# Reordered ends of the attention stages, masked sums first, and held GpSimd work in an attention and expert kernel

**Profiler page.** The page is one execution under the profiler, slowest core; times in us unless marked ns, Lnnn a source line. Parts: engine busy times, 40 slices in busy tenths (PEclk is TensorE's granted clock), DMA queues, the critical chain, the costliest instruction groups (busy, mean ns, idle before and its releaser), DMA issues. The chain is left out here.

```text
span 557.1 us, 11603 instructions
## 1 busy us (share of the span) xinstructions
PE 452.3 (81%) x3048; PEld 395.1 (71%) x3048; DVE 378.2 (68%) x1501; ACT 338.5 (61%) x934; POOL 288.6 (52%) x329
## 2 busy tenths in 40 slices
PE   1789984959999969998889999989748587776992
PEld 1578874949999956676667777767538477776991
DVE  5789975526767612999998999998957154433561
ACT  1568861047767617999869999978521255444660
POOL 5654440264530055887867888866310744565452
PEclk9989995879999999999979999989756979788897
DMA  8842232132431110011111111110111321122010
GB/s 227 282 148 76 62 93 39 29 86 73 110 83 35 35 43 1 20 29 30 29 29 29 48 41 29 30 30 29 29 38 3 90 63 52 50 62 63 30 34 19
DMA packets 45070, 32.42 MB, mean 58 GB/s; under 512 B 13524, under 2 KB 39508, under 8 KB 45012
## 3 DMA queue, kind: packets, MB, share of 16 engines
q1 hardware_dynamic: 39892, 19.11, 12.3%
q0 software_dynamic: 5120, 12.62, 8.6%
HBM read 19.10 MB, written 12.62 MB: 57 GB/s over the span
## 5 line engine op out<-in xcount | busy, mean ns | idle before, releaser
L643 PE MATMUL bank<-WE,hT 128*128 x624 | 90.6, 292 | 25.0 <-issue 13.2
L643 PEld LDWEIGHTS bank<-WE,hT 128*128 128x128 f32 x624 | 82.2, 205 | 27.4 <-issue 27.4
L428 POOL DMA_INDIRECT big<-rows,gidx x64 | 61.3, 958 | 68.8 <-DVE gidx L1153 28.0
L633 PE MATMUL bank<-X,w 128*128 x624 | 87.7, 286 | 3.6 <-ACT X L837 1.9
L633 PEld LDWEIGHTS bank<-X,w 128*128 128x128 f32 x624 | 80.6, 202 | 6.1 <-issue 6.0
L1182 DVE TENSOR_SCALAR hT<-bank,w 128x128 f32<-128x128 f32 x156 | 47.6, 347 | 54.9 <-issue 25.4
L672 PE MATMUL bank<-xbT,WB 128*128 128x256 f32 x224 | 61.6, 408 | 7.1 <-ACT iq L891 6.5
L837 ACT ACTIVATE X<-bank 128x128 f32<-128x128 f32 x64 | 17.7, 277 | 78.0 <-PE bank L624 48.1
L850 ACT ACTIVATE hT<-bank,w 128x128 f32<-128x128 f32 x156 | 48.4, 364 | 24.0 <-PE bank L633 14.2
L842 ACT ACTIVATE w<-WE 128x644 f32 x78 | 57.3, 735 | 1.6 <-DVE big L1194 1.1
L448 POOL DMA_INDIRECT X<-x,pidx x32 | 31.6, 988 | 44.8 <-DMA x<-big 37.3
(11 more groups left out here) (164 smaller groups left out, 1028.0 us busy)
## 6 DMA issues: line engine op xcount, KB each, us to landing
WE<-w_experts SPq DMA_DIRECT2D x2, 2048.0 KB, 11.9
rows<-xf SPq DMA_DIRECT2D x32, 128.0 KB, 2.1
rows<-X SPq DMA_DIRECT2D x32, 128.0 KB, 2.4
X<-x SPq DMA_DIRECT2D x4, 512.0 KB, 7.6
x<-big SPq DMA_DIRECT2D x32, 64.0 KB, 1.6
big<-rows,gidx POOLq DMA_INDIRECT x64
WB<-w_idx SPq DMA_DIRECT2D x1, 640.0 KB, 5.4
WE<-b SPq DMA_DIRECT2D x1, 512.0 KB, 13.2
```

The source lines that it names most:

```text
L428: pool.indirect_dma_start(xg[:, j, :], None, rows_dram[n], bass.IndirectOffsetOnAxis(ap=gidx[:, j:j + 1], axis=0)).then_inc(f["g"][j % G_R ...
L633: mm = pe.matmul(bank[r + 2 * (k // 2)][:, k % 2 * P:(k % 2 + 1) * P], w1[st.slot(1, 4)][:, k * P:(k + 1) * P], moving, start=True, stop=True)
L643: mm = pe.matmul(bank[4 + r][:, 0:D], hT[r][:, k, :], WE[:, bass.ds(expert[(s - 2) % EXPERTS], 1), W2_AT + k * D:W2_AT + (k + 1) * D].rear ...
```

**Timings so far.**

| what | value |
|---|---|
| time, median of 3 | 558.09 us (556.93 to 558.40) |
| the profiled execution's own time | 558.97 us |
| its span in the trace | 557.1 us |
| busy share over the span: TensorE, VectorE, ScalarE, GpSimd | 81%, 68%, 61%, 52% |
| last router logits of the first attention | copied out at 89.06 us |
| last router logits of the indexed attention; end of the routing behind | copied out at 417.09 us; 433.08 us |
| 230 to 260 us, busy VectorE, TensorE, ScalarE, GpSimd | 29.44, 27.18, 27.84, 25.01 of 30 us |
| 400 to 420 us, busy VectorE, TensorE, granted TensorE clock | 12.79, 9.41 of 20 us, 0.59 |

**Task.**

```python
x = x + attn_a(layernorm(x))       # linear attention: softmax over keys, context 32x32 a head, 4 heads
x = x + ffn(layernorm(x))          # 8 experts, one per row
x = x + attn_b(layernorm(x))       # attention masked by an index
x = x + ffn(layernorm(x))

# attn_b: which keys a query may see
head_scores = relu(einsum('bqhd,bkd->bhqk', iq, ik))        # 4 index heads of 64
index_scores = einsum('bhqk,bqh->bqk', head_scores, iw)     # iw = x @ w_iw.T + b_iw
_, top_idx = top_k(index_scores, 32)
logits = einsum('bqd,bkd->bqk', rope(Q), rope(K)) * scale + where(mask(top_idx), 0, -inf)
out = einsum('bqk,bkd->bqd', softmax(logits), V) @ w_o.T + b_o

# ffn: top-1 routing
logits = xt @ Wr + br
gate, idx = max(softmax(logits)), argmax(softmax(logits))
h1 = relu(einsum('xt,W1[idx]') + b1[idx]);  y = (h1 @ W2[idx] + b2[idx]) * gate
```

**Modification.** It moves work within and between engines. At the end of the first attention, batches 13 and 15 use another PSUM bank for their transposes and router products, the transposes go ahead of the router products, and the differences and exponential of the first 24 tiles go into the loop's last steps. In the indexed attention VectorE masks both halves of the logits first, then adds the third and fourth index heads, then `xf` and the shifts, then selects; the router's differences and choices move a step. The index weights' bias is added by VectorE from a broadcast row, in place of a TensorE product and a ScalarE copy. GpSimd waits for `xf` ahead of its rotation products and ahead of its bias. The counts and places of the unread transposes change. Not shown: the load of the broadcast row in place of two small ones, the counts of that semaphore, and moved definitions.

```diff
@@ -30,7 +30,7 @@
...
-KEEP_ROUTE, KEEP_GATHER = 32, 60
+KEEP_SLOTS, KEEP_ROUTE, KEEP_RANK, KEEP_GATHER, KEEP_STATS = 22, 28, 8, 44, 14
...
@@ -293,6 +293,10 @@
         def tiles(b):
             return bass.ds(b * C, C)
+        def late(b):
+
+            return bank[2] if isinstance(b, int) and b >= B - 3 and b % 2 else bank[6]
+
...
@@ -478,33 +481,35 @@
             for s in range(B + 2):
                 b, r = s, s % 2
                 if b < B:
+                    after(pool, tails[1]["xf"], b - 2)
                     pool.wait_ge(b_["pje"], 8 * b + 7)
                     pool.tensor_tensor(qk[r][:, 0:2, :], qk[r][:, 0:2, :], const("cos").unsqueeze(1).to_broadcast([P, 2, S]),
                                        ALU.mult).then_inc(b_["rp"], 1)
                     pool.tensor_tensor(qk[r][:, 2:4, :], qk[r][:, 2:4, :], const("sin").unsqueeze(1).to_broadcast([P, 2, S]),
                                        ALU.mult).then_inc(b_["rp"], 1)
+                    add_heads(b, r, 0)
                     pool.wait_ge(b_["rp"], 2 * (b + 1))
                     after(pool, b_["S"], C * (b - 1))
                     pool.tensor_tensor(qr[r][:, :, :], qk[r][:, 0:2, :], qk[r][:, 2:4, :], ALU.add).then_inc(b_["qr"], 1)
-                    add_heads(b, r, 0)
                     add_heads(b, r, 1)
                 inverse_std(s)
+                if b + 3 < B:
+                    gather_x(b + 3)
                 if b < B:
+                    after(pool, tails[1]["xf"], b - 1)
                     pool.wait_ge(b_["xb"], b + 1)
                     pool.tensor_tensor(X[:, b * C:(b + 1) * C, :], X[:, b * C:(b + 1) * C, :],
                                        bo_bc[:, :].unsqueeze(1).to_broadcast([P, C, D]), ALU.add).then_inc(b_["xo"], 1)
-                if b + 3 < B:
-                    gather_x(b + 3)
             experts_pool(1)
         @block.tensor
         def _(pe):
-            def router(n, b, r, where):
+            def router(n, b, r, where, spare=0):
                 t = tails[n]
...
                 mm.then_inc(t["R"], 1)
@@ -514,11 +519,11 @@
                 for i in range(count):
                     pe.transpose(where, ident, ident)
-            def turn_xf(n, b, r, where):
+            def turn_xf(n, b, r, where, spare=0):
                 t = tails[n]
                 pe.wait_ge(t["xf"], b + 1)
-                after(pe, t["xfT"], b)
-                after(pe, t["lg"], b)
+                after(pe, t["xfT"], b - spare)
+                after(pe, t["lg"], b - spare)
                 for c in range(C):
                     mm = pe.transpose(where[:, c * P:(c + 1) * P], xf[r][:, c, :], ident)
                 mm.then_inc(t["T"], 1)
@@ -546,9 +551,14 @@
                     pe.wait_ge(a_cm, p + 1)
                     pe.matmul(bank[3][:, D:2 * D], cm[q][:, :], WA[:, 3 * D:4 * D], start=True, stop=True).then_inc(a_G, 1)
                 if st.base == 6:
-                    pe.wait_ge(ld_w, 80)
+                    pe.wait_ge(ld_w, 64)
+                if st.base >= B + 2:
+                    if st.on(5, B):
+                        keep_clock(3, bank[1][:, 0:P])
+                        turn_xf(0, st.item(5), st.slot(5, 2), late(st.item(5)), 1)
                 if st.on(6, B):
-                    router(0, st.item(6), st.slot(6, 2), bank[6][:, S:S + C * E])
+                    router(0, st.item(6), st.slot(6, 2), late(st.item(6))[:, S:S + C * E],
+                           int(st.base >= B + 4))
                 if st.on(0, B):
                     k = st.slot(0, 4)
                     pe.wait_ge(a_xaT, b + 1)
...
@@ -564,7 +574,7 @@
                     pe.wait_ge(a_Gs, p + 1)
                     after(pe, a_Hs, p)
                     pe.matmul(bank[7][:, 0:D], WA[:, 0:D], Gs[q][:, :], start=True, stop=True).then_inc(a_H, 1)
-                if st.on(5, B):
+                if st.on(5, B) and st.base < B + 2:
                     turn_xf(0, st.item(5), st.slot(5, 2), bank[6])
                 if st.on(1, B):
                     p, q = st.item(1), st.slot(1, 2)
...
@@ -584,6 +594,7 @@
                     mm.then_inc(a_out, 1)
             def route_tensor(n):
+                keep_clock(KEEP_RANK, bank[1][:, 0:P])
                 pe.wait_ge(rt["rank"], n + 1)
                 pe.matmul(bank[0][:, 0:E], const("below"), incl[:, :, T - 1], start=True, stop=True)
                 pe.matmul(bank[0][:, E:2 * E], ones, incl[:, :, T - 1], start=True, stop=True).then_inc(rt["tot"], 1)
@@ -592,7 +603,7 @@
                     pe.wait_ge(b_["row"], 1)
                     pe.matmul(bank[3][:, 0:D], bv_rep[:, :], WB[:, 7 * D:8 * D], start=True, stop=True)
                     pe.matmul(bank[4][:, 0:D], WB[:, 8 * D:9 * D], WB[:, 7 * D:8 * D], start=True, stop=True).then_inc(b_["wvo"], 1)
-                keep_clock(KEEP_ROUTE, bank[2][:, 0:P])
+                keep_clock(KEEP_SLOTS, bank[2][:, 0:P])
                 pe.wait_ge(rt["part"], n + 1)
                 pe.wait_ge(rt["col"], n + 1)
                 for c in range(T):
...
@@ -653,6 +664,8 @@
             pe.wait_ge(ffns[0]["y"], NT)
             pe.wait_ge(b_["vo"], 2)
             keep_clock(KEEP_GATHER, bank[4][:, 0:P])
+            pe.wait_ge(b_["x"][0], 16 * C)
+            keep_clock(KEEP_STATS, bank[4][:, 0:P])
             def turn_rows(b, r):
                 pe.wait_ge(b_["xb"], b + 1)
...
@@ -703,23 +716,26 @@
                     project(0)
                     project(1)
                     project(2)
+                if st.base == B + 1:
+                    keep_clock(10, bank[2][:, 0:P])
                 if st.on(2, B):
                     b, r = st.item(2), st.slot(2, 2)
                     after(pe, b_["prT"], b)
-                    turn_probabilities(b, r, 0)
                 if st.on(0, B):
                     project(3)
                 if st.on(2, B):
+                    turn_probabilities(b, r, 0)
                     turn_probabilities(b, r, 1).then_inc(b_["PT"], 1)
                 if st.on(0, B):
                     b, r = st.item(0), st.slot(0, 2)
                     after(pe, tails[1]["xfT"], b - 3)
-                    pe.matmul(bank[5][:, S:S + C * IDX_HEADS], ones[0:1, :], rowc[:, 0:C * IDX_HEADS], start=True, stop=False)
                     for c in range(C):
                         mm = pe.matmul(bank[5][:, S + c * IDX_HEADS:S + (c + 1) * IDX_HEADS], xbT[r][:, c * P:(c + 1) * P],
-                                       WB[:, 9 * D:9 * D + IDX_HEADS], start=False, stop=(c == C - 1))
+                                       WB[:, 9 * D:9 * D + IDX_HEADS], start=True, stop=True)
                     mm.then_inc(b_["pj"], 1)
                     index_scores(0)
+                if st.base == B + 1:
+                    keep_clock(2, bank[2][:, 0:P])
                 if st.on(2, B):
                     b, r = st.item(2), st.slot(2, 2)
                     pe.wait_ge(b_["prT"], b + 1)
@@ -732,6 +748,8 @@
                         mm.then_inc(b_["PV"], 1)
                 if st.on(-1, B):
                     turn_rows(st.item(-1), st.slot(-1, 2))
+                if st.base == B + 2:
+                    keep_clock(8, bank[2][:, 0:P])
                 if st.on(3, B):
                     pe.wait_ge(b_["iwe"], st.item(0) + 1 if st.on(0, B) else B)
                     turn_xf(1, st.item(3), st.slot(3, 2), bank[5][:, 0:S])
...
@@ -778,8 +801,12 @@
                     act.wait_ge(a_ekT, p + 1)
                     after(act, a_ctx, p - 1)
                     act.activation(ek[q][:, :, :], bank[5][:, 0:S].rearrange("p (c d) -> p c d", c=C), ACT.Copy).then_inc(a_ek, 1)
+                if st.on(5, B) and st.base >= B + 2:
+                    xf_out(0, st.item(5), st.slot(5, 2), late(st.item(5))[:, 0:S])
                 if st.on(6, B):
-                    logits_out(0, st.item(6), bank[6][:, S:S + C * E])
+                    logits_out(0, st.item(6), late(st.item(6))[:, S:S + C * E])
+                if st.base == B + 2:
+                    route_exp(0, 0)
                 if st.on(1, B):
                     p, q = st.item(1), st.slot(1, 2)
                     act.wait_ge(a_coef, 4 if st.base > 5 else p // 4 + 1)
...
@@ -804,15 +831,10 @@
                     after(act, a_ctx, b - 1)
                     act.activation(va[r][:, :, :], bank[1][:, 0:S].rearrange("p (c d) -> p c d", c=C),
                                    ACT.Copy).then_inc(a_va, 1)
-                if st.on(5, B):
+                if st.on(5, B) and st.base < B + 2:
                     xf_out(0, st.item(5), st.slot(5, 2), bank[6][:, 0:S])
             act.activation(bv_rep[:, :], ones, ACT.Copy, scale=COL[:, 9:10]).then_inc(b_["row"], 1)
-
-            def route_exp(n, k):
-                lo, hi = ((0, EARLY), (EARLY, T))[k]
-                act.wait_ge(rt["sub"], 2 * n + k + 1)
-                act.activation(r_b[:, lo:hi, :], r_a[:, lo:hi, :], ACT.Exp).then_inc(rt["exp"], 1)
             def route_scalar(n):
                 if n == 0:
...
```

(67 more changed lines are left out.)

**Estimate beforehand.** VectorE was taken to pace the steady steps, and one chain over VectorE, ScalarE and TensorE the attention ends and routing. Terms of -4, -4, -1.5, -1.5 and -1 us sum to -12: 546 us, between 540 and 554.

**Outcome.** The edit saved 5.3% of the run time.

The kernel took 530.19 us after the change (median of 10 runs, 527.79 to 532.43) against 559.57 us before (10 runs, 556.93 to 562.88): a ratio of 0.9472, 95% interval 0.9447 to 0.9497, or 29.4 us less. The profiled execution took 531.57 us, with a span of 529.8 us. TensorE was busy 83% of it, VectorE 70%, ScalarE 63%, GpSimd 54%; the mean granted clock rose from 0.907 to 0.925.

The account below looks back on a forecast made before the run.

Parts of the forecast that it names:

- The steady steps: Indexed attention, VectorE setting the pace: held GpSimd products' gain set against index weights and possible mask waits, -1 us.
- Holding GpSimd's products until xf is done could give 5 us over 14 steps: Steady steps of the indexed attention: xf averages 599 ns against 0.26 us at the quiet end; gain 5 us.
- 2.5 us for the index weights: Steady steps of the indexed attention: index weights, now VectorE's, cost about 2.5 us, set against the gain.
- some waiting of the masks: Steady steps: masks put straight behind the last selection may wait for the penalties; counted within the -1 us.
- The end of the first attention: Second bank turns the last batch some 2 us sooner, 2 us of early choices leave the chain, less fillers: -4 us.
- The end of the indexed attention: Choices behind xf 1.8 us, fillers on PV, transposes and router 1.5, differences after the masks 0.8: -4 us.
- the shorter fillers in two routings: Ahead of the L601 products: ten fewer of 32 fillers are 1.9 us, probably half let through, twice: -1.5 us.
- Choices behind xf give 1.8 us: End of the indexed attention: early choices, from 412.42, hold the last xf until 414.27; moving them behind gives 1.8 us.
- the 1.5 us for the unread transposes: End of the indexed attention: fillers on the last PV (2.09 us at the low clock), transposes and router give 1.5 us.
- The start of the indexed attention: The first batch's shift no longer waits for the second gather: -1.5 us.
- The way to the other side: Steady steps: masks wait about 0.5 us for penalties in 16 steps, held GpSimd delays as much: 16 us, 562 us.

**Why the prediction was right in its direction and wrong in its size.**

The forecast was 12 us less, 546 us, between 540 and 554; the kernel took 530.2 us, 29.4 less. The main cause, and most of what the forecast missed, is that VectorE no longer stands blocked by GpSimd in the steps of the indexed attention: two pairs of `xf` had taken 3.42 us instead of 0.60 beside GpSimd's products, and single additions of index heads up to 0.99 instead of 0.48. From the index weights of the first batch to those of the last the trace went from 173.5 to 158.3 us, 15.2 less. With GpSimd's new wait for `xf` ahead of its products alone, put into the kernel before, this stretch fell by 9.2 us and the kernel's time from 557.8 to 551.8 us. With VectorE's and GpSimd's new orders together, waits included, the stretch fell by 12.4 us and the time from 557.6 to 547.2 us.

**The steady steps, expected at -1 us: wrong, and the only large error.** The step that failed is "Holding GpSimd's products until xf is done could give 5 us over 14 steps", set against 2.5 us for the index weights and some waiting of the masks. The steps lost 15.2 us, 9.2 of them by that wait alone in the kernel before.

- *The mean was read as spread.* The profile gave 599 ns for one `xf`. Two of 16 pairs took 3.42 us and the others at most 0.60, so it was an accident of two steps, not a tax on each.
- *Only the blocked operation was priced.* A blocked `xf` delays the shift behind it, ScalarE's normalised rows and TensorE's transposes; TensorE idled 2.25 us, and its granted clock was 0.50 from 287 to 292 us. The two accidents made four steps 10.8 us too long, where the excess of the two operations is 5.6 us.
- *Other victims were left out.* The third-head and fourth-head additions were blocked as well: 0.86 or 0.93 us instead of 0.48 for one beside a head sum, 1.42 instead of 0.87 for a pair beside the bias. In the kernel after with the steps put back, where the first happened in each step, the step was 11.35 us; with the bias moved back ahead of the gathers it was 11.22; in the kernel after it is 10.67.
- *The costs set against it were not paid.* VectorE waited 0.2 us in all for ScalarE's penalties. The index weights take VectorE 0.16 us a step, but its next operation starts 0.07 us behind their start, and a copy went from ScalarE. With both new orders but the old index weights and probability transposes a step was 10.94 us, against 10.67 with all.

**The end of the first attention, expected at -4 us: right.** This and the next two are read from the traces; the changed ends were not run one by one. With a second bank the last logits came out at 86.36 us instead of 89.06. The early choices were then done, so the late ones started 5.2 us sooner, and the list of the first routing was ready 5.1 us sooner. In the four traces with the changed ends it stood at 98.1 to 100.2 us, in the four without at 104.7 to 105.3.

**The end of the indexed attention, expected at -4 us, and the shorter fillers in two routings, at -1.5 us: right in sum, in part by luck.** From the last index weights to the second list 5.3 us went, but only 2.8 to 3.3 in the three other traces with the same ends. One term failed: "Choices behind xf give 1.8 us". The change moves only the gates behind the last `xf`, and that `xf` waits for GpSimd's inverse deviations too, so it started 0.6 us sooner after its rows, where at most 0.7 was to be had. The last product of probabilities and values took 1.16 instead of 2.09 us, forecast within the 1.5 us for the unread transposes ("fillers"), but with the same ones it took 1.69 to 2.07 us in the three other traces. Of the routing's shorter fill 0.8 us came through in the second routing: 22 unread transposes stand there instead of 32, and VectorE's slot masks now set the start of the products. In the first routing the products already followed the masks as closely before, 1.6 us behind their start in both traces, so nothing came of it there.

**The start of the indexed attention, expected at -1.5 us: of the right order, not isolated.** The trace has 2.4 us to the first index weights, 1.0 counted to ScalarE's first copy of a query, but this stretch also holds an expert stage, and with GpSimd's new wait alone, an edit that lies behind it, the indexed attention began 3.1 us later.

**The way to the other side, 16 us lost to late penalties and a held GpSimd: did not happen.** The kernel after took 530.2 us with GpSimd's waits and 532.4 without them, so they hold nothing back that the loop needs, and the penalties cost VectorE 0.2 us in all.

The additive check: the changed ends with the old orders in the steps, and the index weights on VectorE, took 543.4 us, 14.4 below the kernel before. That includes about 3 us by which the steps were shorter (170.5 against 173.5 us, as the two engines met in other phases), so ends and start are worth about 11.4 us where 11 were forecast. The agreement is better than its parts: by the landmarks of that trace the first list came 7.1 us sooner, the start gave 1.2 and the end 2.8. The sum missed by the steps.

**What to carry to other kernels.**

Before a mean from the profile goes into a sum, look at its single values: two instances of nearly six times the length are another thing than all of them a little longer, and they drag along what depends on them. Before the price of moving an operation goes in, find in the diff where its call stands, and look what else the operation behind it waits for. Where VectorE sets the pace, look in the timeline for VectorE operations that start beside a GpSimd operation and end with it, and move one of the two; then look again, for a new order can put another operation in the way. A wait that costs the slack engine nothing may be a cheap guard; where the order alone keeps the two apart in most steps it brings little, here about 2 us.

**What the runs showed of the hardware.**

In some pairs of operations VectorE stood until GpSimd's was over. `xf`, a tensor_scalar in float32 from SBUF to SBUF, took 3.42 instead of 0.60 us for two beside GpSimd's products; the scalar_tensor_tensor additions with two SBUF tensors took 0.93 instead of 0.48. The masks that read their logits from PSUM kept to 0.43 us at most beside GpSimd work, and the selection's match_replace to 0.44. The Trainium skill, "SBUF — State Buffer", section "Who interferes with whom", says the two share a pair of ports that is locked for a whole instruction, and names as users tensor_scalar in its two-port modes and VectorE operations with two SBUF inputs where GpSimd reads SBUF. The traces agree in that both kinds were blocked; in which mode `xf` ran they do not show.

Not every GpSimd operation that reads SBUF blocked such an addition. Beside the power that gives `rs`, on four numbers a partition, a pair of third-head additions took its usual 0.88 us in the kernel after:

```profile
286.69 1.03 POOL L464 TENSOR_TENSOR rs<-vpe,mhalf 128x4 f32<-128x4 f32 x1
...
286.91 0.88 DVE L1300 SCALAR_TENSOR_TENSOR wk<-big,iw,head_sum 128x256 f32<-128x256 f32 x2
```

The same section has the loser blocked until the holder's instruction ends. In one case here that holds: with the old steps put back, `xf` ended with the first product and `nb` with the second. In the blocked pair at 279.92 VectorE stayed blocked through two products running back to back, 2.5 us, and not only through the first. And the product is recorded as starting at 280.75, while a second `xf` that was not blocked would have been over by about 280.5. The records of GpSimd's starts are rough, so whether the product held the ports earlier than it shows stays open. The wait on `xf` took the blockage away although that product did not start later against its gather: 0.98 us behind its start, against 0.96 in the blocked case. The gather itself is not the holder, for with the wait `xf` ran beside it in the same phase in 0.59 us.
